# Moving the residual copy and the dt sums in a selective-scan pipeline, and merging two GpSimd products

### What does this kernel compute?

```python
u, z = split(x @ in_proj_w.T)
u = silu(causal_conv4(u) + conv_b)
dt, Bm, Cm = split(u @ x_proj_w.T)                 # rank 4, 16 states, 16 states
dt = softplus(dt @ dt_proj_w.T + dt_proj_b)
def step(h, (dt, B, C, u)):                        # along the sequence, h is [batch, 128, 16]
    h = exp(dt * A) * h + (dt * u) * B
    y = sum_n(h * C)
y = (y + u * D) * silu(z)
x = x + y @ out_proj_w.T                           # the residual
```

### What does the change do?

It does four things. On ScalarE the copy of the residual sum (`take_x`) of tile t - 1, which stood at the end of tile t, is made after the second decay pair of tile t + 1. On TensorE the sums of dt (`add_relu`, `add_log`) come ahead of `project_out`, and `z_in` comes after `spread_b` and the first `u_in` since its bank is now freed later. On GpSimd the products with B for k = 2 and k = 3, one before and one after the first product with C, become one instruction of 3072 elements a partition at the head of the tile. The two rows of the packed weights that it reads change places, and the semaphore counts follow.

```diff
@@ TensorE, tile
                 first = isinstance(t, int) and t == 0
+                spread_b(t, r, 1)
+                if more == 2:
+                    u_in(t + 2, img2, (0, 1))
                 if more:
                     pe.wait_ge(sem["bc_out"], t + 2)
                     wait(pe, sem["res"], t - 1)
                     z_in(t + 1, img1)
-                spread_b(t, r, 1)
-                if more == 2:
-                    u_in(t + 2, img2, (0, 1))
...
                 sum_y(t, r, 1)
+                if more == 2:
+                    add_relu(t + 2)
+                    add_log(t + 2)
                 if not first:
...
                     project_out(t - 1)
-                if more == 2:
-                    add_relu(t + 2)
-                    add_log(t + 2)
                 sum_y(t, r, 2)
@@ ScalarE, tile
                     if j == 1 and not first:
                         carry(1 - r, p + r - 1, (Q - 1, Q))
+                        if not (isinstance(t, int) and t == 1):
+                            take_x(t - 2)
...
-                        if not first:
-                            take_x(t - 1)
...
             tile_pairs(act, pair)
+            take_x(NT - 2)
             take_x(NT - 1)
@@ VectorE, scan
                 else:
-                    dve.wait_ge(sem["dbu_p"], 2 * t + k - 1)
+                    dve.wait_ge(sem["dbu_p"], t + 1)
@@ GpSimd
-            def times_b(t, r, p, k):
-                if k == 2:
-                    pool.wait_ge(s_cb[r], 64 * (p + 1))
-                    pool.wait_ge(s_dw[r], 64 * (p + 1))
-                wait(pool, sem["hc"], Q * (t - 2) + k + 1)
-                wait(pool, sem["carry"], 2 * t - 5 + k)
-                nc.gpsimd.tensor_tensor(driven(r, k), dwq[:, r, :, 1, :], spread(cbq[:, r, Q + 3 - k, :]), ALU.mult
+            def times_b(t, r, p):
+                pool.wait_ge(s_cb[r], 64 * (p + 1))
+                pool.wait_ge(s_dw[r], 64 * (p + 1))
+                wait(pool, sem["hc"], Q * (t - 1))
+                wait(pool, sem["carry"], 2 * t - 2)
+                nc.gpsimd.tensor_tensor(h[:, r, 2 * Q:N, 1:T + 1].rearrange("p (k g) t -> p k g t", k=2),
+                                        dwq[:, r, :, 1, :].unsqueeze(1).to_broadcast([P, 2, Q, T]),
+                                        cbq[:, r, Q:Q + 2, :].unsqueeze(2).to_broadcast([P, 2, Q, T]), ALU.mult
                                         ).then_inc(sem["dbu_p"], 1)
...
             def tile(t, r, p, last):
-                times_b(t, r, p, 2)
-                times_c(t, r, p, 0)
-                times_b(t, r, p, 3)
-                for k in range(1, Q):
+                times_b(t, r, p)
+                for k in range(Q):
                     times_c(t, r, p, k)
```

More of the change, by code:

```diff
@@ L746, in send @@
                 bc_out, dt_out, w = count(t + 1), count(t + 1), count(t + 1)
-                decayed, by_b, mixed, by_b_p = count((t - 1) * N), count((t - 1) * 2), count((t - 1) * Q), count((t - 1) * 2)
+                decayed, by_b, mixed, by_b_p = count((t - 1) * N), count((t - 1) * 2), count((t - 1) * Q), count(t - 1)
                 sp_.wait_ge(sem["bc_out"], bc_out)
@@ L1392, in pack @@
     state = g("x_proj_w")[4:].reshape(2, Q, Q, P)
-    put("bc", np.concatenate([state[1].transpose(1, 0, 2), state[0, Q - 1][:, None], state[0, Q - 2][:, None]], 1).reshape(Q * QR, P).T)
+    put("bc", np.concatenate([state[1].transpose(1, 0, 2), state[0, Q - 2][:, None], state[0, Q - 1][:, None]], 1).reshape(Q * QR, P).T)
     put("brep", np.repeat(state[0].reshape(N, P), QW, 0).T)
```

### What did one profiled run look like?

The page is one execution under the profiler, slowest core; times in us unless marked ns, Lnnn a source line. Parts: engine busy times, 40 slices in busy tenths (PEclk is TensorE's granted clock), DMA queues, the critical chain, the costliest instruction groups (busy, mean ns, idle before and its releaser), DMA issues. The chain is left out here.

```text
span 1915.6 us, 26655 instructions
## 1 busy us (share of the span) xinstructions
PE 1444.1 (75%) x7872; PEld 994.8 (52%) x7873; DVE 1196.8 (62%) x1279; ACT 946.9 (49%) x1835; POOL 1193.9 (62%) x740
## 2 busy tenths in 40 slices
PE   7677777767755699999956677767777662899993
PEld 4343333333323699999834333333333332899992
DVE  2788888888866322222143888888888857444443
ACT  5777777777733111111136777777777631001102
POOL 0789989999970344444201999999999830455540
PEclk9889889988967799999968889898988876899996
DMA  3866776776638011101043766776677643111114
GB/s 105 179 140 152 156 157 142 155 160 142 143 94 362 28 34 38 38 33 38 25 130 89 160 153 142 158 162 136 149 155 160 133 196 118 45 49 44 49 41 156
DMA packets 76249, 227.32 MB, mean 119 GB/s; under 512 B 11952, under 2 KB 27696, under 8 KB 66736
## 3 DMA queue, kind: packets, MB, share of 16 engines
q1 hardware_dynamic: 67952, 204.27, 43.4%
q0 software_dynamic: 8256, 22.56, 3.6%
HBM read 187.78 MB, written 38.99 MB: 118 GB/s over the span
## 5 line engine op out<-in xcount | busy, mean ns | idle before, releaser
L627 DVE TENSOR_TENSOR_SCAN L_h<-ps,L_h 128x770 f32<-128x770 f32 x384 | 656.9, 1747 | 88.3 <-ACT ps L517 87.5
L694 POOL TENSOR_TENSOR L_h<-L_h,L_cbq 128x1536 f32<-128x1536 f32 x192 | 607.1, 3173 | 75.9 <-DVE L_h L627 75.8
L517 ACT ACTIVATE ps<-L_dwq,L_negA 128x384 f32<-128x384 f32 x768 | 413.0, 573 | 88.9 <-DVE L_h L627 72.5
L381 PE MATMUL ps<-L_h,same 128*32 128x384 f32 x1536 | 204.2, 570 | 216.6 <-POOL L_h L694 216.2
L703 POOL TENSOR_TENSOR L_h<-L_dwq,L_cbq 128x1536 f32<-128x1536 f32 x96 | 331.1, 3449 | 32.5 <-DMA L_cbq<-cb_rows 32.5
L614 DVE TENSOR_TENSOR L_h<-L_dwq,ps 128x1536 f32<-128x1536 f32 x96 | 167.2, 1741 | 61.6 <-DMA L_dwq<-dw_rows 54.3
L381 PEld LDWEIGHTS ps<-L_h,same 128*32 128x32 f32 x1536 | 37.1, 114 | 313.4 <-POOL L_h L694 271.1
L1156 ACT ACTIVATE L0e_hT<-ps 128x512 f32<-128x512 f32 x86 | 51.4, 597 | 266.7 <-PE ps L1123 266.7
L1173 DVE COPY Xn<-L_w 128x2048 f32 x86 | 107.4, 1251 | 116.3 <-PE ps L1123 108.4
L1123 PE MATMUL ps<-L0e_xT,Xn 128*128 128x128 f32 x1376 | 159.1, 277 | 2.8 <-DVE Xn L1173 2.8
L1123 PEld LDWEIGHTS ps<-L0e_xT,Xn 128*128 128x128 f32 x1376 | 158.8, 194 | 4.3 <-issue 3.2
(11 more groups left out here) (282 smaller groups left out, 2172.6 us busy)
## 6 DMA issues: line engine op xcount, KB each, us to landing
L_dwq<-dw_rows SPq DMA_DIRECT2D x192, 384.0 KB, 6.9
L_cbq<-cb_rows SPq DMA_DIRECT2D x192, 288.0 KB, 11.0
dw_rows<-L_dw SPq DMA_DIRECT2D x48, 384.0 KB, 2.3
L_w<-in_up SPq DMA_DIRECT2D x16, 1024.0 KB, 12.0
L_w<-in_down SPq DMA_DIRECT2D x8, 1024.0 KB, 26.6
tok_rows<-Xn SPq DMA_DIRECT2D x6, 768.0 KB, 12.8
L0s_got<-results SPq DMA_DIRECT2D x18, 256.0 KB, 3.1
L1s_got<-results SPq DMA_DIRECT2D x18, 256.0 KB, 3.6
```

Of the source, the lines that this page charges most:

```text
L381: mm = nc.tensor.matmul(y_ps[g * QW:(g + 1) * QW, :], same[:, 0:QW], hc[:, (k % 2) * Q + g, :], start=False, stop=(k == Q - 1))
L517: nc.scalar.activation(da(c), dwq[:, r, c % Q, 0, :], ACT.Exp, scale=negA[:, 0, c:c + 1]).then_inc(sem["da"], 1)
L627: nc.vector.tensor_tensor_scan(h_pair(r, j), da_pair(j), h_pair(r, j), 0.0, ALU.mult, ALU.add).then_inc(sem["scan"], 1)
L694: nc.gpsimd.tensor_tensor(hc[:, at:at + Q, :], driven(r, k), spread(cbq[:, r, k, :]), ALU.mult).then_inc(sem["hc"], 1)
```

### What were the times without the change?

| | before |
|---|---|
| median of 3 runs | 1916.5 us (1911.9 to 1917.78) |
| profiled execution, its own time | 1917.4 us |
| its span in the profile | 1915.6 us |
| TensorE busy | 1444.1 us (75%) |
| VectorE busy | 1196.8 us (62%) |
| GpSimd busy | 1193.9 us (62%) |
| ScalarE busy | 946.9 us (49%) |
| granted TensorE clock, mean | 0.883 |

### What was expected?

VectorE's own round of about 19.7 us was to bound a tile. Tiles of 21.2 less 19.9 to 20.1 us save 1.1 to 1.3 us, over about 46 tiles 50 to 60 us: from 1916.5 to 1863 us, range 1838 to 1897 us.

### Did it help?

Run time stayed within half a per cent, up by 0.33%.

The kernel after takes 1923.56 us (median of 20 runs, 1913.98 to 1929.51) against 1916.9 us (20 runs, 1911.9 to 1924.06) for the kernel before. The ratio is 1.0033, 95% interval 1.002 to 1.0046. So it is 6.7 us slower, a third of a per cent, where I had forecast 1863 us and a range of 1838 to 1897 us.

The account below looks back on a forecast made before the run.

Parts of the forecast that it names:

- the copy and the decays behind it stretch every second tile: On ScalarE: the residual copy waits up to 3.95 us for the output projection, and the next tile's decays stand behind it.
- the moves take this wait away: On VectorE: the first scan's wait of 2.0 to 2.4 us for the decays goes.
- The step that failed: On GpSimd: the merged product delays the first product with C by 3.4 us; the second, releasing the dt sums, ends as before.
- 50 to 60 us on the two moves: Scan tiles: 21.2 us falls to 19.9 to 20.1, saving 1.1 to 1.3 us a tile over about 46 tiles.
- the shorter of the two alternating tiles, 19.7 us: On VectorE: its own round of about 19.7 us is what is left, with 1.1 us for the spread dt rows.
- The rival that I named: GpSimd's merged product takes clearly longer than two or comes late for the fifth scan: about 1950 us; chance of slower 0.08.

### Why was the prediction wrong?

The main cause of the measured 1923.6 us: the merged product of GpSimd holds back the first product with C by 3.25 us, and TensorE's spread of B for the next tile stands in its program behind the sum that waits for that product. VectorE, which had waited up to 2.4 us for the decays at the head of every second tile, now waits up to 3.0 us for the spread in the middle of most tiles (78.3 us in all). That costs 31.0 us and eats the 24.3 us that the two moves gain. With the merged product split again and the moves kept, the kernel took 1892.6 us; with the merged product kept and the spread issued ahead of the sum, it took 1892.7 us.

TensorE's clock makes both kernels slower, but it is not why the change fails. With small matmuls in TensorE's idle time, whose results nobody uses (the fillers below) and which keep the clock up, the kernel before took 1876.1 us and the kernel after 1879.0 us; the same with the moves and without the merged product took 1859.5 us. So some 19.5 of the 31.0 us remain at the full clock. The other 11.5 us or so would be the clock's part, an estimate, since the extra matmuls do not stand in the same places: the spread now runs behind the idle stretch, in many tiles at half the clock.

Point by point:

- That the copy and the decays behind it stretch every second tile, and that the moves take this wait away, was right: VectorE's wait for the decays fell from 87.5 to 45.3 us, and ScalarE's wait for the copy from 125.0 to 23.0 us.
- The step that failed: "It moves the first product with C back by 3.4 us, but the second, which releases the dt sums, ends as before." I followed what the second product releases and not what the first one does. The 3.4 us were about right (3.25 us), and so was the second product, which ends about 13 us behind the head of the tile in the rows of both kernels. What hangs on the first one was left out: a sum on TensorE, and behind it the spread, which does not need that sum at all. It cost 31.0 us (1892.6 to 1923.6 us).
- A term was mis-sized as well. I put 50 to 60 us on the two moves, from tiles of 21.2 us before and 19.9 to 20.1 us behind the moves; they measured 24.3 us (1916.9 to 1892.6 us), with tiles of 21.06 and 20.5 us. The forecast took nearly the shorter of the two alternating tiles, 19.7 us, as what every tile would take, and had no term for ScalarE's wait for the dt sums. That wait grew from 60.5 to 97.8 us, and VectorE's wait behind it from 31.1 to 49.1 us. In the rows of that kernel the dt sums start only behind the second sum over states and then run at half of TensorE's clock. Filling TensorE's idle time with small matmuls brought the wait to 44.5 us, the tile to 19.6 us and the kernel to 1859.5 us. Issuing the dt sums ahead of that second sum gave only 1.0 us (1892.7 to 1891.7 us, in the kernel with the merged product and the spread ahead), at a still lower clock; how much is order and how much is clock stays open.
- The clock was not in the forecast at all, though the page of before gives it as 0.883 on the mean. Filling the idle time took 40.8 us off the kernel before (to 1876.1 us), 33.1 us off the kernel with the moves, and 44.6 us off the kernel after (1879.0 us with ten fillers). In the rows read, the change moved TensorE's long idle stretch: 4.8 us ahead of the second sum before, 3.8 us ahead of the first sum now (0.2 us there before), so that the spread behind it took 1.53 us instead of 0.91. The granted clock of the first scan stage (80 to 450 us) fell from 0.91 to 0.86, but it did so with the moves alone as well. With fillers in both kernels the moves are worth 16.6 us (1876.1 to 1859.5 us) and not more.
- The rival that I named, a merged product that takes longer than two, did not come true: it took 6.71 us, 0.19 us less than two of 3.45, and only 3.2 us of VectorE's waits for its scans are put down to it, over the whole run. The Trainium skill (GPSIMD Engine Reference, Elementwise — side-by-side cycle accounting) lists a fixed dispatch cost for each instruction; the saving agrees in sign with one such cost less. The 9 us saved in all (331.1 to 322.0 us of GpSimd's time) did not matter, since GpSimd waited for VectorE anyway (85.9 us before its products with C).
- The losses do not add. The merged product alone, on the kernel before, cost 10 us (1915.5 to 1925.2 us) against 31 us on top of the moves, because a VectorE held in mid-tile meets less of the wait for the decays (its idle time before the products grew by 50.1 us, that before the scans fell by 32.0 us). The moves are bound to one another too: the later copy alone gave 1914.4 us, as ScalarE then waited 116.4 us for the dt sums, and the earlier dt sums alone 1967.2 us, as it then waited 201.5 us for the copy.

How the 33 to 45 us of the clock divide between the spread, the sums and the dt sums was not measured. That the fillers act through the clock, and not in some other way, rests on three things: the granted clock of the stage (0.86 to 1.00), the durations (1.65 to 0.91 us), and four fillers instead of ten giving 1903.3 us at a mean clock of 0.897, between the other two.

### What carries over to other kernels?

When an instruction is made later on one engine, go through everything that it releases, and through what stands behind each of those waits on their own engines, needed or not: here the order of two calls on TensorE cost 31 us, and in the kernel before the same order had cost nothing (1914.9 us with the two exchanged, 1915.5 us without). Where a round alternates between a short and a long one, the short one is a bound and no forecast: look at what else in it would be late once the long wait is gone. And where TensorE waits in each round and the page shows that its clock is often down, put the clock into the sum, and try matmuls that nobody needs in the idle time: they gave 1.4 to 2.3% in the four kernels here. Before calling the clock the cause of a difference, fill the idle time in both kernels: here both gained over 40 us, and the change was still worth nothing.

### What did the runs show of the hardware?

- Behind idle stretches of 3.8 to 4.8 us TensorE ran at 0.50 of its clock (from about 305.3 to 312 us in the kernel after); two matmuls of 128x384 took 1.65 us against 0.91. The fall can come late: there the first 0.85 us of work behind the stretch still had 1.00. With 1.16 us of fillers and an idle stretch of 2.75 us behind them the clock fell too, in some tiles; in the kernel after with the spread ahead, stretches of 0.88 and 2.29 us left the work behind them at its full speed in one tile (0.91 us for two such matmuls).
- Small float32 matmuls of 128x128 took about 0.25 us each (10 calls, 20 instructions in the trace, in 2.50 us) and held the clock at 1.00 through the first scan stage, which had had 0.86.
- One GpSimd product of 3072 elements a partition with two broadcasts took 6.71 us, two of 1536 took 6.90 us.
